# Set-up of a tower kernel merged into one stage, its word counts moved to TensorE, and slots taken in two levels

### Which function is being tuned?

```python
x = layernorm(relu(emb[tokens] @ W1 + b1) @ W2 + b2)         # one row per word of the vocabulary is enough
q, v = linear(wq, x[:, a2a]), linear(wv, x[:, a2a])          # attention over the 255 places named in a2a
a = softmax(-|q - k|_1 / 8, over the named places and a zero)
y = sum over heads of a @ v, gated, projected
# graph layer, per edge src -> dst, 4 heads of 4 features
e = leaky_relu(a_src[src] + a_dst[dst])
agg[dst] = sum(softmax over the edges of dst (e) * h[src])
```

### Which lines change?

Three parts. (1) `token_tables`, `load_words` and the first part of `name_edges` become one stage, `set_up`; its transfers are issued together, and the integer work on the edges' numbers runs between the steps of the first layer norm. The words' cast to bf16 moves from VectorE to ScalarE, into `word_projections`, which also waits for the two rows in DRAM. (2) The 32 counting passes in the loop of `name_edges` go. In `word_projections`, VectorE makes 64 one-hot tiles of 128 words x 256 (`match_words`), and TensorE sums them over the named places by 64 matmuls (`sum_words`) and turns the sums. (3) In `aggregate`, the slot is chosen in two levels: two predicated copies of 8 x 48 elements move the upper three slots over the lower three, inside PSUM, and then one plain and two predicated copies (for each of two halves) take one of three slots. `lay_codes` makes 3 masks in place of 6.

```diff
-                token_tables(nc, c, w, tab_h, tab_x, tab_xt)
-                load_words(nc, c, w, words, chosen)
+                set_up(nc, c, w, tab_h, tab_x, tab_xt, words_i, words_in, rows_sent, chosen, lo_t, hi_t, lo_row, hi_row, table_of, sides, half_p, word_col, picks, vocab)
...
@@ set_up, new: transfers
+                sp.dma_start(src[:, :], w["edges"][0].rearrange("(p c) -> p c", p=P)).then_inc(src_in, 16)
+                load_all(sp, [(emb_t[:, :], w["emb_t"]), (w1_t[:, :], w["tok_w1_t"]), (b1[:, :], w["tok_b1"]),
+                              (w2_t[:, :], w["tok_w2_t"]), (gamma[:, :], on_every_partition(w["tok_gamma"], D)),
+                              (beta[:, :], on_every_partition(w["tok_beta"], D))], loaded)
+                sp.wait_ge(made, 1)
...
+                    sp.dma_start(named_i[:, 0:1], w["a2a"][0:P].rearrange("(p o) -> p o", o=1)).then_inc(named_in, 16)
...
+                    sp.dma_start(words_i[j], on_every_partition(half, NODES // 2)).then_inc(words_in, 16)
+                sp.wait_ge(turned_sb, 2)
+                sp.dma_start(lo_row.rearrange("(a l p) -> l a p", l=P, p=P), lo_t[:, :].rearrange("l (a p) -> l a p", p=P)).then_inc(sent, 16)
...
@@ set_up, new: VectorE, between the steps of the first norm
+                    if calls[0] == 1:
+                        codes_done.add(v.tensor_scalar(lo_i[:, :], src[:, :], P - 1, None, ALU.bitwise_and))
+                    elif calls[0] == 2:
+                        codes_done.add(v.tensor_scalar(hi_i[:, :], src[:, :], 7, NH - 1, ALU.logical_shift_right, ALU.bitwise_and))
+                    elif calls[0] == 3:
+                        codes_done.wait(dve)
+                        v.tensor_copy(lo_b[:, :], lo_i[:, :]).then_inc(codes_ready, 1)
+                    elif calls[0] == 4:
+                        v.tensor_copy(hi_b[:, :], hi_i[:, :]).then_inc(codes_ready, 1)
...
@@ word_projections
+                sp.wait_ge(sent, 32)
...
+                def sum_words(first, last):
+                    for n in range(first, last):
+                        pe.wait_ge(word_ready, n + 1)
+                        end = nc.tensor.matmul(sum_ps[:, :], picks[:, n // 8, n % 8], word_hot[:, n % 8], start=(n == 0), stop=(n == TILES - 1))
+                        end.then_inc(word_used, 1)
+
+                sum_words(0, 16)
...
+                    sum_words(16 + 6 * a, 22 + 6 * a)
...
+                sum_words(40, TILES)
...
+                def match_words(first, last):
+                    for n in range(first, last):
+                        if n >= 8:
+                            dve.wait_ge(word_used, n - 7)
+                        nc.vector.tensor_scalar(word_hot[:, n % 8], vocab[:, :], word_col[:, n:n + 1], None, ALU.is_equal).then_inc(word_ready, 1)
+
+                match_words(0, 16)
...
+                act.wait_ge(words_in, 32)
+                for j in range(2):
+                    nc.scalar.copy(words[:, j * (NODES // 2):(j + 1) * (NODES // 2)], words_i[j])
                 act.wait_ge(keys_ready, 1)
                 nc.scalar.mul(t.negkey[:, :], key[:, :, :].rearrange("p a u -> p (a u)"), -1.0)
...
@@ name_edges
-                    if g % 4 == 3:
-                        count(g // 4)
...
@@ lay_codes
-                for k in range(SLOTS):
+                done.add(v.tensor_scalar(upper[:, :], slot[:, :], float(PICKS), None, ALU.is_ge))
+                done.wait(dve)
+                v.tensor_copy(masks[:, 0], upper[:, :])
+                done.add(v.scalar_tensor_tensor(slot[:, :], upper[:, :], -float(PICKS), slot[:, :], ALU.mult, ALU.add))
+                done.wait(dve)
+                for k in range(1, PICKS):
                     v.tensor_scalar(masks[:, k], slot[:, :], float(k), None, ALU.is_equal)
...
@@ aggregate, take(g)
-                    for k in range(SLOTS):
+                    for k in range(PICKS + 1):
                         for s in range(2):
                             if k:
-                                dve.wait_ge(slots_taken, g * 2 * (SLOTS - 1) + 2 * k - 1 + s)
-                            last = v.copy_predicated(got[:, b % RING, at + s * HC:at + (s + 1) * HC],
-                                                     masks[:, k, g * GC + s * HC:g * GC + (s + 1) * HC].unsqueeze(2).to_broadcast([P, HC, GF]),
-                                                     row_ps[g % 2][:, s * HC:(s + 1) * HC, k * GF:(k + 1) * GF])
-                            if k < SLOTS - 1:
+                                dve.wait_ge(slots_taken, g * 2 * PICKS + 2 * k - 1 + s)
+                            new = got[:, b % RING, at + s * HC:at + (s + 1) * HC]
+                            rows_of = row_ps[g % 2][:, s * HC:(s + 1) * HC]
+                            mask = masks[:, max(k - 1, 0), g * GC + s * HC:g * GC + (s + 1) * HC].unsqueeze(2)
+                            if k == 0:
+                                last = v.copy_predicated(rows_of[:, :, 0:PICKS * GF], mask.to_broadcast([P, HC, PICKS * GF]),
+                                                         rows_of[:, :, PICKS * GF:SLOTS * GF])
+                            elif k == 1:
+                                last = v.tensor_copy(new, rows_of[:, :, 0:GF])
+                            else:
+                                last = v.copy_predicated(new, mask.to_broadcast([P, HC, GF]), rows_of[:, :, (k - 1) * GF:k * GF])
+                            if k < PICKS:
                                 last.then_inc(slots_taken, 1)
```

More of the change, by code:

```diff
@@ L178, in root @@
         self.nc.scalar.activation(self.std[:, :], self.var[:, :], ACT.Sqrt).then_inc(self.std_ready, 1)
[L181 to L245, removed]
@@ L296, in make_gaps, with word_projections @@
                                       bias=self.negkey[:, n:n + 1]).then_inc(self.gap_ready, 1)
-def word_projections(nc, c, w, tab_xt, t):
+def word_projections(nc, c, w, tab_xt, t, words_i, words_in, sent, words, word_col, picks, vocab):
     HALF, BLOCKS, PAIRS = t.HALF, t.BLOCKS, t.PAIRS
@@ L1050, in _, with set_up @@
                 v.tensor_copy(bounds.total[:, :], total_ps[:, :])
-def load_words(nc, c, w, words, chosen):
+def set_up(nc, c, w, tab_h, tab_x, tab_xt, words_i, words_in, sent, chosen_words, lo_t, hi_t, lo_row, hi_row, table, sides, half_p, word_col, picks, vocab):
+    NH = NODES // P
     with Stage(nc, c) as ctx:
-        sb = ctx.sb
-        words_i = sb("words_i", [P, NODES], I32)
+        sb, sem = ctx.sb, ctx.sem
+        emb_t, w1_t, b1 = sb("emb_t", [D, VOCAB]), sb("w1_t", [D, D]), sb("b1", [D, 1])
+        w2_t, gamma, beta = sb("w2_t", [D + 1, D]), sb("gamma", [P, D]), sb("beta", [P, D])
+        hid = sb("hid", [D + 1, VOCAB])
+        centred, square = sb("centred", [P, 2, D]), sb("square", [P, 2, D])
+        src = sb("src", [P, COLS], I32)
+        lo_i, hi_i = sb("lo_i", [P, COLS], I32), sb("hi_i", [P, COLS], I32)
+        lo_b, hi_b = sb("lo_b", [P, COLS], BF16), sb("hi_b", [P, COLS], BF16)
+        tok_i, tok = sb("tok_i", [NH, P], I32), sb("tok", [NH, P])
+        tok_col_i, tok_lo_i, tok_hi_i = (sb(n, [P, NH], I32) for n in ("tok_col_i", "tok_lo_i", "tok_hi_i"))
+        tok_lo, tok_hi, base = sb("tok_lo", [P, NH]), sb("tok_hi", [P, NH]), sb("base", [P, NH])
@@ new lines, in set_up @@
+        chosen = sb("chosen", [P, SEQ // P])
+        small_ps = ctx.ps("small_ps", [P, 4 * P])
+        hid_ps, xt_ps = small_ps[0:D, 0:VOCAB], small_ps[0:D, VOCAB:2 * VOCAB]
+        out_ps = ctx.ps("out_ps", [P, 2, D])
+        tok_ps, chosen_ps = ctx.ps("tok_ps", [P, NH])[:, :], ctx.ps("chosen_ps", [P, SEQ // P])[:, :]
+        count_ps = ctx.ps("count_ps", [P, 2, SEQ // 2])
+        turn_ps = [ctx.ps(f"turn_ps{j}", [P, COLS // 2], BF16) for j in range(2)]
+        loaded, hid_done, act_done, out_done, x_done, xt_done, step = map(
+            sem, ("loaded", "hid_done", "act_done", "out_done", "x_done", "xt_done", "step"))
@@ new lines, in _ @@
+                    sp.dma_start(named_i[0:KEYS - P, 1:2], w["a2a"][P:KEYS].rearrange("(p o) -> p o", o=1)).then_inc(named_in, 16)
+                sp.dma_start(tok_i[:, :], w["tokens"].rearrange("(h l) -> h l", l=P)).then_inc(tok_in, 16)
+                for j in range(2):
+                    half = w["tokens"][j * (NODES // 2):(j + 1) * (NODES // 2)]
+                    sp.dma_start(words_i[j], on_every_partition(half, NODES // 2)).then_inc(words_in, 16)
+                sp.wait_ge(turned_sb, 2)
@@ L1099, in _ @@
+                pe.wait_ge(act_done, 2)
+                for j in range(2):
+                    last = nc.tensor.matmul(out_ps[:, j], hid[:, j * P:(j + 1) * P], w2_t[:, :], start=True, stop=True)
+                last.then_inc(out_done, 1)
                 pe.wait_ge(names_ready, 1)
+                for q in range(SEQ // P):
+                    for j in range(2):
+                        last = nc.tensor.matmul(chosen_ps[:, q:q + 1], names[:, j, q * P:(q + 1) * P], ones_b[:, 0:1], start=(j == 0), stop=(j == 1))
@@ L1104, in _ @@
```

(110 more changed lines are left out.)

182 lines of the change are left out of this document (40 added, 142 removed).

### What does the profiler show before the change?

One profiled execution on the slowest core, in us unless ns is written; L12 is line 12 of the kernel. 1 busy time (PEld: TensorE's weight loads), 2 busy tenths in 40 slices (PEclk: granted clock), 3 DMA queues, 4 the chain that ended last, 5 costly groups with the idle time before them and its releaser, 6 DMA issues. The chain is left out here.

```text
span 2718.1 us, 63000 instructions
## 1 busy us (share of the span) xinstructions
PE 2273.1 (84%) x26101; PEld 1772.6 (65%) x26101; DVE 2113.9 (78%) x4453; ACT 1377.5 (51%) x2054; POOL 280.0 (10%) x307
## 2 busy tenths in 40 slices
PE   2688889657778787798899999999988978998969
PEld 1455558546667634498899999999956654333548
DVE  2799999988897647657999999999972774665454
ACT  0334459546667201266578787877822425335322
POOL 0000000000000560071000000000007230110100
PEclk9999999869899797999899999999986989998979
DMA  2799981000000110223132333233321000000057
GB/s 82 227 283 284 283 260 27 0 0 1 1 1 1 33 23 1 55 87 133 63 126 106 131 105 127 109 125 112 128 106 27 2 1 1 0 0 0 5 111 172
DMA packets 101931, 226.74 MB, mean 83 GB/s; under 512 B 24038, under 2 KB 56678, under 8 KB 98920
## 3 DMA queue, kind: packets, MB, share of 16 engines
q1 hardware_dynamic: 91048, 194.85, 23.6%
q10 hardware_dynamic: 4608, 27.27, 2.5%
q0 software_dynamic: 6144, 3.03, 0.7%
HBM read 186.65 MB, written 38.40 MB: 83 GB/s over the span
## 5 line engine op out<-in xcount | busy, mean ns | idle before, releaser
L1587 PE MATMUL s_row_ps<-s_table,s_hot 128*128 128x96 bf16 x18432 | 791.7, 207 | 44.8 <-DVE s_hot L1675 24.2
L1587 PEld LDWEIGHTS s_row_ps<-s_table,s_hot 128*128 128x128 bf16 x18432 | 790.0, 98 | 46.4 <-issue 29.2
L279 PE MATMUL s_dist_ps<-s_gap,s_pick 128*128 128x256 f32 x2048 | 496.7, 394 | 20.2 <-ACT s_gap L295 20.2
L295 ACT ACTIVATE s_gap<-s_query,s_negkey 128x256 f32<-128x256 f32 x1024 | 429.6, 503 | 146.6 <-PE s_dist_ps L279 135.8
L279 PEld LDWEIGHTS s_dist_ps<-s_gap,s_pick 128*128 128x128 f32 x2048 | 386.3, 195 | 127.7 <-ACT s_gap L295 48.8
L1687 DVE COPY_PREDICATED s_got<-s_masks,s_row_ps 128x128 f32<-128x128 uint8 x1536 | 316.5, 294 | 53.1 <-PE s_row_ps L1587 50.8
L1634 ACT ACTIVATE s_hot<-s_square,ones 128x2048 bf16<-128x2048 bf16 x128 | 255.4, 1995 | 98.7 <-PE s_row_ps L1587 98.1
L1628 ACT ACTIVATE s_square<-s_code,s_minus_name 128x2048 bf16<-128x2048 f16 x128 | 255.7, 1998 | 38.0 <-DMA s_code<-code_row 30.7
L1675 DVE TENSOR_SCALAR s_hot<-s_code,s_code_name 128x2048 bf16<-128x2048 f16 x256 | 180.2, 745 | 4.0 <-DMA s_code<-code_row 4.0
L675 DVE SCALAR_TENSOR_TENSOR s_kept<-s_hi,s_half_p,s_row_ps 128x1024 f16<-128x1024 uint8 x128 | 163.0, 1274 | 0.0
L1856 POOL DMA_INDIRECT s_mine<-slot_rows,s_end_i x64 | 65.5, 1023 | 813.6 <-POOLq L1563 794.4
(11 more groups left out here) (490 smaller groups left out, 2952.8 us busy)
## 6 DMA issues: line engine op xcount, KB each, us to landing
s_lo<-lo_row SPq DMA_DIRECT2D x128, 512.0 KB, 5.8
s_code<-code_row SPq DMA_DIRECT2D x128, 512.0 KB
slot_rows<-s_rows ACTq DMA_DIRECT2D x16, 1536.0 KB, 5.3
s_hi<-hi_row SPq DMA_DIRECT2D x256, 64.0 KB, 4.2
s_broad<-gate_rows SPq DMA_DIRECT2D x32, 512.0 KB, 13.3
s_words_i<-in_tokens SPq DMA_DIRECT2D x1, 4096.0 KB, 11.8
start_rows<-zeros SPq DMA_DIRECT2D x1, 4096.0 KB
s_dst_rows<-start_rows SPq DMA_DIRECT2D x1, 4096.0 KB, 12.2
```

The source lines that it names most:

```text
L279: nc.tensor.matmul(self.dist_ps[row % 2][:, :], self.pick[:, HALF - 1 - u:3 * HALF - 1 - u], self.gap[:, n % self.AHEAD], start=False, sto ...
L295: self.nc.scalar.activation(self.gap[:, n % self.AHEAD], self.query[:, row // 4], ACT.Relu, bias=self.negkey[:, n:n + 1]).then_inc(self.ga ...
L1587: last = nc.tensor.matmul(row_ps[half][:, k, 0:SLOTS * GF], hot[:, half, m, k * P:(k + 1) * P], table[:, s, m].rearrange("p k f -> p (k f) ...
```

### What were the times without the change?

| | |
|---|---|
| time, median of 3 runs | 2720.82 us (2716.93 to 2742.42) |
| profiled execution, its own time | 2719.89 us |
| its span | 2718.1 us |
| TensorE busy (matmuls) | 2273.1 us, 84% |
| VectorE busy | 2113.9 us, 78% |
| ScalarE busy | 1377.5 us, 51% |
| DMA | 226.74 MB, mean 83 GB/s |

### What was predicted before the run?

Limits differed by place: transfers in the naming loop, TensorE's own time in the aggregation, where VectorE was 99% busy. Savings of 18 (set-up), 8 (loop) and 16 (aggregation) summed to 42 us, giving 2679 us, range 2650 to 2708.

### Faster or slower?

New time over old: 0.9872, so faster.

The changed kernel takes 2689.74 us (median of 4 runs, 2685.11 to 2692.96) against 2720.7 us before. The ratio is 0.9872, with a 95% interval of 0.9826 to 0.9919: 31 us, or 1.3%, faster. The profiled execution takes 2689.9 us, its span is 2688.2 us.

What follows compares the result with a forecast made beforehand.

Steps and rivals of the forecast that it cites:

- The set-up's term: Set-up: merging runs the second stage's 19.1 us and the wait for words beside the norms; 18 us off, net of compares.
- the price of the compares: Projections: 64 compares of 256 columns at an estimated 0.15 us each, 10 us, partly inside waits.
- its 8 us: Naming loop: dropping 32 counts that cost VectorE 40.9 us gives back only 8 us.
- the transfers are next in line: Naming loop: with the DMA share already 0.93 at 282 GB/s, transfers limit the gain to 8 us.
- The aggregation's term: Aggregation: cheaper slot choice saves VectorE 35 us, of which 16 us reach the end.
- The saving on VectorE: Aggregation: the two-level choice takes 2.2 us a group against 2.47, 35 us less in all.
- the 0.96 forecast: Aggregation: the two wide predicated copies, at an estimated 0.48 us each, cost a group 0.96 us.
- the 2.47 us taken for a group before: Aggregation: 12 predicated copies taking 316.5 us in 128 groups were priced at 2.47 us a group, 0.206 us each.
- The strongest way to the slower side: Aggregation: half-rate PSUM copies, about 0.9 us each, make VectorE the limit, 77 us more, 2772 us; slower by over 1%: 0.07.
- TensorE's own time alone would cap what reaches the end: Aggregation: TensorE, matmuls busy 791.7 us and 24.2 us idle behind VectorE's compares, caps the gain at 16 us.
- The new masks: Masks for the slot choice: the new ones were forecast as a wash, with no gain or loss.

### Why was the prediction right, and which terms were off?

The change was forecast at 2679 us (2650 to 2708, faster by over 1% with a chance of 0.78); it took 2689.74 us, 31 us less than before where 42 were forecast. The direction and range hold, and the sum was 11 us too large.

**The main cause of the gain is the merged set-up.** With it alone (the word counts left in the naming loop, six slots as before) the kernel took 2692.15 us, a ratio of 0.9875 to the kernel before; the whole change has 0.9872. The naming loop's first load is then issued at 49.7 us where it was at 83.3. Three stages that each waited for their own transfers (20.9, 22.3 and 19.1 us) became one of 28.4, with the integer work inside the norm's chain. This holds only with the short transfers ahead of the large one. With the 4 MB broadcast of the words issued first in place of behind the short ones, the projections began at 37.7 us and not at 28.35. How the 34 us divide between transfers that no longer wait and work that now overlaps was not measured. The Trainium skill, "DMA: Bandwidth & Descriptors", section "Queues, rings and completion order", says that an engine consumes a ring's descriptors in order; the trace agrees, as the 1 MB of edges then landed 14.1 us after their issue in place of 5.2.

**The set-up's term, 18 us forecast and 19.0 measured, was right by two errors that cancel, which is luck.** It counted on 19.1 us from the second set-up stage (it opens with the first load of the edges, which the prediction calls their second) and on some of the wait for the words, less part of 10 us for 64 compares. In fact the stages ahead of the projections gave 34 us, since the 22.3 us of `load_words` went too, and the projections grew by 15, from 21 to 36 us. The step that failed on the cost side is the price of the compares: 0.15 us each, "partly inside waits". They were issued every 0.20 us (24 in 4.78 us), and their cost was not their own time alone. In the query loop each group of six sits in a round trip between the two engines, 3.3 to 3.4 us a step where it was 0.85 to 0.9. That, up to the keys, is 9.6 us; 6.9 more stand in front of the first value projection.

**So the counts' move costs more than it brings.** The naming loop was forecast to give 8 us and gave 8.2 in the two profiles. It varied, though: three other runs with the counts moved had 295.9, 298.8 and 303.6 us, and the two with the counts in the loop 302.5 and 307.1, so 6 us is the better figure. The forecast gave no working for its 8 us, so how close it came is in part luck. With the counts put back in the loop the kernel took 2684.79 us, a ratio of 0.9849, and with that on top of the old slots 0.9875 against 0.9904: 5 and 9 us less time. The intervals of each pair overlap; the stage times carry the reading: 15 us lost against 6 gained.

**Why only a few of the 41 us of counting came back in the loop was forecast rightly: the transfers are next in line.** The 41 us are a sum of durations that overlap their neighbours; VectorE's busy time in the loop fell by 32. The DMA share went from 0.93 to full between 90 and 250 us, and VectorE's wait for the low row from 26.3 to 45.1 us. With the high row's transfers left out for all but four groups, a fifth of the bytes, the loop took 249.4 us in place of 297.5 (a single run).

**The aggregation's term was the large miss: 16 us forecast, 7.9 measured.** With the old choice among six slots and all else changed, that stage took 880.5 us, as before the change, so the 8 us are the new copies' own. The saving on VectorE was forecast at 35 us and is 29: the pair of wide copies takes 0.93 to 1.06 us, near the 0.96 forecast, but the 2.47 us taken for a group before were a sum of busy times; from the first copy to the next compare the choice for one group went from about 2.36 to 2.14 us. The strongest way to the slower side was that a copy that reads and writes PSUM runs at half the rate, about 0.9 us each; the pair took 0.93 to 1.06 us, so it fell. One such copy of 384 columns takes 566 ns, one of 128 columns from PSUM to SBUF 294, which makes 1.06 ns a column, if both have the same fixed part. The Trainium skill, "VectorE: DVE Perf Modes", section "Why PSUM operands drop a tier", caps f32 with an operand in PSUM at the 1x rate; the trace agrees, as its 1.06 ns a column is close to the page's one result a cycle at 0.96 GHz.

The step that failed is that TensorE's own time alone would cap what reaches the end, with 16 of its 24.2 us of waiting for VectorE's compares gone. Only 5.4 went (24.2 to 18.8). The aggregation has two limits. VectorE works through the edges in 16 blocks. The last ones come every 8 groups of columns, and 8 groups take 49 us before and after: TensorE's pace, with nothing to gain. The ten periods ahead of these have 7 groups each. There a period took 44.8 us, all of it VectorE's work. The saving of 1.5 us a period brought it to 44.3 only, since VectorE then stood waiting for TensorE in the light groups (1.0 us in the period read), while TensorE still waited 1.36 us behind the one group in which VectorE has 9.8 us of work. Two PSUM buffers cover about 8.7 us of VectorE's work in one group. That is an estimate: 6.1 us for the group under way and 2.6 us of the one before it, as VectorE needs 3.5 of its 6.1 us for choice and compare. The 1.36 us of waiting in 9.8 would make it 8.4. With the same scans shared as 7, 7, 6 and none over the last four steps, so that none falls into the heavy group, the stage took 859.5 us in place of 872.3, TensorE's wait for the compares fell from 18.8 to 5.1 us, and the kernel took 2683.34 us (0.9842). Against the kernel before, that stage is then 20.7 us shorter, so the forecast 16 were within reach once the load of VectorE was even.

**The rest of the miss, 5 us, lies ahead of the aggregation and behind it, and is not work of the change.** The stretch from the sort to the aggregation went from 760.1 to 763.3 us, and what follows the aggregation from 688.8 to 690.8. All seven kernels with the merged set-up show 761.5 to 764.7 us in the first, and 690.5 to 696.2 in the second. The new masks are in the first and cost nothing, as forecast: their stage takes 15.2 us before, 15.4 after and 15.2 with the old masks put back. 2.8 us of the 3.2 fall into one part of it, which holds the same 804 matmuls before and after and goes with TensorE's granted clock:

```profile
898.60:1127.60 229.00, 191.96 (x804) 108.16 (x804) 145.81 (x214) 31.83 (x30) 71.53 (x66) 0.84 0.06 15
```

```profile
871.70:1103.50 231.80, 195.34 (x804) 111.92 (x804) 145.80 (x214) 31.85 (x30) 71.55 (x66) 0.82 0.05 14
```

The first row is the kernel before, the second the changed one. The kernels with the counts back in the loop and with the scans shared out have 0.84 there and take 229.2 and 229.0 us; the other four have 0.82 and take 231.9 to 232.2. Why the clock stands lower in some of them stays open. The 2.0 us behind the aggregation are less than the 5.7 by which kernels with the same code there differ; no run here isolates them.

In span the shortfall adds up: 8.1 us in the aggregation and 5.2 ahead of it and behind it, less 1.0 and 0.2 us that set-up and loop gave beyond their terms, make the 12.1 us between the 42 forecast and the 29.9 measured.

### What carries over to other kernels?

When work is moved off an engine, price the new place by the chain it enters: 64 compares of 0.2 us between a projection and its copy cost 15 us, and the loop they left got only 6 back because transfers set its pace. Don't add up the durations of instructions that overlap: 40.9 us of counts were 32 of VectorE's time, and 2.47 us of copies 2.36. When two engines alternate over two buffers, look at the heaviest step and not the average: sharing the same work more evenly brought 13 us where cutting 29 us of it had brought 8. The cut had to come first: before it VectorE was busy for 44.6 of the 45 us between 1427 and 1472 us, so that sharing alone had nothing to win. That is argued from this window and was not run, and neither were the shared scans together with the counts left in the loop. Issue short transfers that a chain starts with ahead of the large ones that are needed late.

### What did the runs show of the hardware beyond what was expected?

The granted clock on record for the projections is 1.00 in the kernel before (21 us) and in the one with the counts in the loop. It is 0.70 over the 36 us of the changed kernel, and 0.50, the lower of the two levels (1.2 GHz), in the middle of it. The windows of the changed kernel:

```profile
28.00:40.00 12.00, 8.10 (x32) 3.25 (x32) 7.56 (x41) 7.11 (x2) 0.37 (x2) 0.81 0.10 28
40.00:50.00 10.00, 6.63 (x20) 2.58 (x19) 5.27 (x21) 0.39 (x1) 0.00 (x0) 0.50 0.00 0
50.00:64.00 14.00, 11.59 (x120) 6.77 (x119) 6.59 (x29) 0.67 (x1) 0.00 (x0) 0.74 0.00 1
```

TensorE had done short bursts with idle gaps since 10 us. The durations follow this record within the changed kernel, but not between the kernels. First the changed kernel, a query's pair of matmuls and four matmuls of the values, both at 1.00 on record (33 to 34 us and 54 to 58 us); then the same four in the kernel before, also at 1.00 on record:

```profile
33.89 0.67 PE L277 MATMUL s_q_ps<-s_tab_xt,s_wq_t 65*128 65x256 f32 x2 [1.60 <-DVE s_twice L321]
56.85 0.65 PE L291 MATMUL s_v_ps<-s_wv_t,s_tab_xt 65*64 65x256 f32 x4 [0.53 <-DVE s_value L338]
```

```profile
57.41 1.12 PE L339 MATMUL s_v_ps<-s_wv_t,s_tab_xt 65*64 65x256 f32 x4 [0.53 <-DVE s_value L374]
```

At 0.50 the query's pair takes 1.22 us in the changed kernel. The key's pair takes 1.22 there too, and 1.22 in the kernel before. So by its durations TensorE ran the projections of the kernel before at the pace of the lower level, whatever the record says: in these traces a 1.00 on record ahead of the naming loop is no proof of full speed. The low level doesn't explain the 15 us either. The kernel before had that pace too, and the value projections got faster in the changed one.

Leaving out a fifth of the loop's bytes took 48 us of 297.5, 16%, off it, at 272 GB/s against 284 in the changed kernel (80 to 362 us). Transfers had held the loop; without that fifth, TensorE and VectorE are busy for 239 of 250 us.
